# Bank plan and destination fields made between the dense tiles, mix weights made at the end of the dense block

## The diff under test

The fields are made one operation a tile in tiles 33 to 39, and turned and copied in tiles 38 to 44; the plan is cut into 11 parts, one each fourth tile from tile 4. Their stores to `dlrows`, `keytab` and `bank_plan` are issued among the tile loads. `w_out` is loaded in the tile loop. What `mix_weights` did stands at the end of the dense block, without a block of its own; its result is stored to a table `mixtab` in DRAM, and the next block loads it into `mix` and `ksum` ahead of its first use. The PE pipeline of the dense block is fully unrolled (`straight=NT`). The scratch of the moved work lies in `attr`, `pos` and other pieces; the turned fields go to PSUM banks 5 and 6.

```diff
-        bank_rows = used.take(6 * (NS + 1))[0:1].rearrange("p (j n) -> p j n", j=6)
-        ranks = used.take(NS + 1, I32)[0:1]
-        plan = Pieces(spare).take(4 * (NS + 1), I32)[0:1]
+        dst_f, work = used.take(2 * SG * P).rearrange("p (b n) -> p b n", n=P), used.take(2 * SG * P)
+        dst16 = used.take(4 * P).bitcast(BF16).rearrange("p (g n) -> p g n", g=SG)
+        wo = used.take(KC * D).rearrange("p (c n) -> p c n", c=KC)
+        kv, kvT, diag = (used.take(KC * P).rearrange("p (c n) -> p c n", c=KC) for _ in range(3))
+        mixed = pos[:].rearrange("p a b -> p (a b)")[:, 0:KC * D + D]
...
+            def store_fields(t, s, i):
+                if t == FIELDS_AT - 1:
+                    sp.wait_ge(split_ready, SG)
+                    sp.dma_start(wo, w_out.rearrange("(c p) n -> p c n", p=P)).then_inc(wo_in, 16)
+                if t == FIELDS_AT + 2:
+                    sp.wait_ge(rows_ready, 1)
+                    for g in range(SG):
+                        sp.dma_start(dlrows.rearrange("q (k n) -> (q k) n", k=QUAD)[g * P:(g + 1) * P, :], dst16[:, g, :]
+                                     ).then_inc(stored, 16)
+                if t == FIELDS_AT + 6:
+                    sp.wait_ge(fields_ready, 1)
+                    sp.dma_start(keytab[0:1].rearrange("(o n) -> o n", o=1), c.minus_half[0:1, :]).then_inc(stored, 16)
+                    for g in range(SG):
+                        sp.dma_start(key_rows(g), own[:, 2 * g:2 * g + 2, :].rearrange("p e n -> p (e n)")
+                                     ).then_inc(stored, 16)
+                if t == 4 * PLAN_PARTS:
+                    sp.wait_ge(plan_ready, 1)
+                    sp.dma_start(bank_plan, plan).then_inc(stored, 16)
+
+            pipeline(sp, NT, [(0, load), (3, store), (4, store_split), (5, store_fields)], R, straight=NT)
+            sp.wait_ge(mixed_ready, 1)
+            sp.dma_start(mixtab, mixed).then_inc(stored, 16)
...
+            def edge_fields(t, s, i):
+                if t == FIELDS_AT:
+                    done(V.tensor_copy(dst_f, dst_i[:]))
+                    done(V.tensor_scalar(after[:], first_node[:], 1.0, None, ALU.add))
+                if t == FIELDS_AT + 1:
+                    done(V.tensor_tensor(group(dst_f), group(dst_f), wide(first_node[:]), ALU.subtract))
+                if t == FIELDS_AT + 2:
+                    V.tensor_copy(dst16, group(dst_f)).then_inc(rows_ready, 1)
+                if t == FIELDS_AT + 3:
+                    done(V.tensor_scalar(own, dst_f, 0.0, None, ALU.is_ge))
+                if t == FIELDS_AT + 4:
+                    done(V.scalar_tensor_tensor(out=own, in0=dst_f, scalar=float(P), in1=own, op0=ALU.is_lt, op1=ALU.mult))
+                if t == FIELDS_AT + 5:
+                    done(V.tensor_tensor(wide_work, group(dst_f), wide(after[:]), ALU.add))
+                if t == FIELDS_AT + 6:
+                    V.tensor_tensor(group(own), wide_work, group(own), ALU.mult).then_inc(fields_ready, 1)
+                if t == FIELDS_AT + 7:
+                    V.memset(kv, 0.0).then_inc(kv_zero, 1)
+                if FIELDS_AT + 8 <= t < FIELDS_AT + 8 + SG:
+                    if t == FIELDS_AT + 8:
+                        dve.wait_ge(turned, 1)
+                    g = t - FIELDS_AT - 8
+                    n = min(P, NS - g * P)
+                    bank = c.ps[5 + g // 2][:, (g % 2) * 2 * P:(g % 2 + 1) * 2 * P]
+                    V.tensor_copy(dl[:, g * P:g * P + n, :], bank.rearrange("p (e n) -> p n e", e=2)[:, 0:n, :])
+
+            def bank_steps(t, s, i):
+                if t % 4 == 0 and t // 4 - 1 in range(PLAN_PARTS):
+                    plan_banks(V, done, block_row, bank_rows, ranks, plan, t // 4 - 1)
+                    if t // 4 == PLAN_PARTS:
+                        dve.sem_inc(plan_ready, 1)
+
+            pipeline(dve, NT, [(1, feature_map), (0, negative_part), (0, split_attr), (0, edge_fields), (0, bank_steps)],
+                     R, straight=NT)
+
+            dve.wait_ge(kv_used, LAST + 1)
+            dve.wait_ge(kv_zero, 1)
+            V.tensor_copy(sums[:], kv_ps[:, :, P]).then_inc(sums_ready, 1)
+            for hd in range(HEADS):
+                rows = slice(HD * hd % P, HD * hd % P + HD)
+                V.tensor_copy(kv[rows, HD * hd // P, rows], kv_ps[rows, HD * hd // P, rows]).then_inc(kv_ready, 1)
+            dve.wait_ge(sums_ready, 1)
+            for m in range(KC):
+                V.tensor_scalar(diag[:, m, :], c.ident[:], sums[:, m:m + 1], None, ALU.mult).then_inc(diag_ready, 1)
+            dve.wait_ge(kv_turned, 1)
+            V.tensor_copy(kvT, kvT_ps).then_inc(kvT_ready, 1)
             dve.wait_ge(qk_ready, NT)
-            done(V.tensor_copy(dst_f, dst_i[:]))
...
+            dve.wait_ge(mix_made, 1)
+            V.tensor_copy(mixed[:, KC * D:].rearrange("p (c n) -> p c n", c=KC), ksum_ps)
+            V.tensor_copy(mixed[:, 0:KC * D].rearrange("p (c n) -> p c n", c=KC), mix_ps).then_inc(mixed_ready, 1)
...
+            def turn_fields(t, s, i):
+                if t == FIELDS_AT + 5:
+                    pe.wait_ge(rows_ready, 1)
+                    for n in range(2 * SG):
+                        last = nc.tensor.transpose(c.ps[5 + n // 4][:, (n % 4) * P:(n % 4 + 1) * P], dst_f[:, n, :], c.ident[:])
+                    last.then_inc(turned, 1)
+
+            pipeline(pe, NT, [(0, project), (2, sum_kv), (0, turn_fields)], R, straight=NT)
+            pe.wait_ge(kv_ready, HEADS)
+            for m in range(KC):
+                last = nc.tensor.transpose(kvT_ps[:, m, :], kv[:, m, :], c.ident[:])
+            last.then_inc(kv_turned, 1)
             pe.wait_ge(exp_ready, NT)
-            pe.wait_ge(rows_ready, 1)
-            for n in range(2 * SG):
-                last = nc.tensor.transpose(c.ps[n // 4][:, (n % 4) * P:(n % 4 + 1) * P], dst_f[:, n, :], c.ident[:])
-            last.then_inc(turned, 1)
+            pe.wait_ge(diag_ready, KC)
+            for m in range(KC):
+                nc.tensor.matmul(ksum_ps[:, m, :], c.ones[:], diag[:, m, :], start=True, stop=True)
+            pe.wait_ge(kvT_ready, 1)
+            pe.wait_ge(wo_in, 16)
+            for m in range(KC):
+                last = nc.tensor.matmul(mix_ps[:, m, :], kvT[:, m, :], wo[:, m, :], start=True, stop=True)
+            last.then_inc(mix_made, 1)
...
-def mix_weights(nc, c, w_out, mix, ksum):
...
+def plan_banks(V, done, block_row, rows, ranks, plan, part):
+
+    block, new, keep, before, rank, home = rows
     n = NS + 1
...
+    if part == 0:
+        done(V.memset(block[:, NS:n], -1.0))
+        done(V.tensor_copy(block[:, 0:NS], block_row[0:1, 0:NS]))
+        V.memset(new[:, 0:1], 0.0)
+        V.memset(before[:, 0:1], 0.0)
+        done(V.memset(home, 0.0))
+    if part == 1:
+        done(V.tensor_tensor(new[:, 1:n], block[:, 1:n], block[:, 0:NS], ALU.not_equal))
+        done(V.tensor_scalar(keep, new, -1.0, 1.0, ALU.mult, ALU.add))
+    if part == 2:
+        done(V.tensor_tensor(before[:, 1:n], new[:, 1:n], block[:, 0:NS], ALU.mult))
+    if part == 3:
+        done(V.tensor_tensor_scan(rank, new, home, 0.0, ALU.add, ALU.add))
+    if part == 4:
...
+    if part >= 5:
...
+FIELDS_AT = 33
+PLAN_PARTS = 11
...
+            for out, lo in ((mix[:].rearrange("p c n -> p (c n)"), 0), (ksum[:], KC * D)):
+                sp.dma_start(out, mixtab[:, lo:lo + (KC * D if lo == 0 else D)]).then_inc(mix_in, 16)
...
             def attend(t, s, i):
+                if isinstance(t, int) and t == 0:
+                    pe.wait_ge(mix_in, 32)
...
             def normalise_q(t, s, i):
+                if isinstance(t, int) and t == 0:
+                    dve.wait_ge(mix_in, 32)
...
-                mix_weights(nc, c, io["w_out"], mix, ksum)
```

More of the change, by code:

```diff
@@ L599, in project_dense @@
 def project_dense(nc, c, r1, wall, xTtab, qtab, htab, mtab, src, alpha, spare, msg, dst_i, attr, first_node, dl,
-                  attr_parts, dlrows, keytab, block_row, bank_plan):
+                  attr_parts, dlrows, keytab, block_row, bank_plan, w_out, mixtab):
     with ExitStack() as ctx:
@@ L618, in project_dense @@
         q_out = [sem(f"q_out{s}") for s in range(R)]
-        dst_f = neg[:].rearrange("p a (b n) -> p (a b) n", n=P)
         own = dst_i[:].bitcast(F32)
@@ L625, in project_dense @@
         attr_rest = later.take(4 * P)
-        dst16 = attr_rest.bitcast(BF16).rearrange("p (g n) -> p g n", g=SG)
         split = later.take(2 * 3 * 4 * P, BF16).rearrange("p (a b c n) -> p a b c n", a=2, b=3, c=4)
         used = Pieces(attr[:].rearrange("p a n -> p (a n)"))
-        bank_rows = used.take(6 * (NS + 1))[0:1].rearrange("p (j n) -> p j n", j=6)
-        ranks = used.take(NS + 1, I32)[0:1]
-        plan = Pieces(spare).take(4 * (NS + 1), I32)[0:1]
+        dst_f, work = used.take(2 * SG * P).rearrange("p (b n) -> p b n", n=P), used.take(2 * SG * P)
[3 more added lines that the diff above has]
```

(63 more changed lines are left out.)

## The computation

```python
q, k = elu(q) + 1, elu(k) + 1                       # x @ w_qkv, 8 heads of 32
kv = einsum('bnhd,bnhm->bhdm', k, v)
z = 1.0 / (einsum('bnhd,bhd->bnh', q, k.sum(axis=1)) + EPS_ATTN)
out = einsum('bnhd,bhdm,bnh->bnhm', q, kv, z).reshape(B, N, D) @ w_out + b_out
...
amax = segment_max(alpha, dst)                      # graph attention, edges sorted by dst
ex = exp(alpha - amax[dst])
out = segment_sum(h_src * (ex / denom[dst])[..., None], dst)
```

## The kernel as it stood

| what | value |
|---|---|
| time, median of 3 runs | 2838.08 us (2834.68 to 2838.53) |
| the profiled execution's own time, and its span | 2839.95 us, 2837.9 us |
| busy: PE, DVE, ACT, POOL | 82%, 66%, 41%, 41% |
| dense tiles, about 163 to 315 us | one tile each 3.03 us |
| 313 to 350 us | PE busy 5.64 of 37 us, DVE 25.98 of 37 us |
| 350 to 400 us | PE busy 36.23 of 50 us, DVE 35.10 of 50 us |

### One profiled run, no edit

How to read it: one execution, slowest core, us unless ns; L and a number is a source line. 1 busy time by engine, 2 the same in 40 slices (tenths; PEclk the granted TensorE clock), 3 DMA queues, 4 the chain that set the end, 5 groups by cost and what they waited for, 6 DMA issues and landing times. The chain is left out here.

```text
span 2837.9 us, 49212 instructions
## 1 busy us (share of the span) xinstructions
PE 2318.4 (82%) x10496; PEld 1683.9 (59%) x10497; DVE 1873.2 (66%) x4161; ACT 1160.6 (41%) x2656; POOL 1167.4 (41%) x1091
## 2 busy tenths in 40 slices
PE   5699578876887888627999999442999999999997
PEld 3455355655655655416777777341677777777675
DVE  6555588887888987798999998652344433333343
ACT  5355266766667766624443344220111111111111
POOL 1377477777777777303211110484111111111111
PEclk9799789999999999858999999555999999999998
DMA  7789689999998998415999997683222222222221
GB/s 230 211 263 312 211 272 288 293 293 274 292 296 277 304 290 279 126 60 169 297 294 296 293 295 249 235 285 129 31 34 34 34 32 34 32 33 34 34 34 23
DMA packets 301088, 532.24 MB, mean 188 GB/s; under 512 B 47568, under 2 KB 182541, under 8 KB 288189
## 3 DMA queue, kind: packets, MB, share of 16 engines
q1 hardware_dynamic: 227100, 287.53, 33.0%
q0 software_dynamic: 58736, 135.68, 19.0%
q10 hardware_dynamic: 15152, 108.04, 10.0%
HBM read 346.82 MB, written 184.23 MB: 187 GB/s over the span
## 5 line engine op out<-in xcount | busy, mean ns | idle before, releaser
L585 POOL DMA_INDIRECT msg<-htab,big x784 | 749.5, 956 | 290.6 <-issue 235.7
L1071 PE MATMUL banks<-big,onehotT 128*128 x1760 | 510.0, 415 | 44.8 <-DVE eprod L1201 40.6
L1981 POOL DMA_INDIRECT out<-big,node x105 | 163.2, 1554 | 708.7 <-DVE big L2086 701.5
L1531 PE MATMUL banks<-msg,onehot 128*128 128x264 f32 x1760 | 422.5, 394 | 14.7 <-DVE msg L1486 6.4
L1071 PEld LDWEIGHTS banks<-big,onehotT 128*128 128x128 f32 x1760 | 318.1, 201 | 116.8 <-issue 76.8
L2034 PE MATMUL banks<-w,big 128*128 x1680 | 381.5, 380 | 2.4 <-DVE big L2077 2.4
L1201 DVE TENSOR_TENSOR eprod<-banks,enc 128x528 f32<-128x528 f32 x440 | 306.2, 705 | 115.7 <-PE banks L1071 74.1
L2012 PE MATMUL banks<-big 128*128 x840 | 380.3, 596 | 0.4 <-issue 0.2
L1531 PEld LDWEIGHTS banks<-msg,onehot 128*128 128x128 f32 x1760 | 327.2, 191 | 84.9 <-issue 30.4
L2034 PEld LDWEIGHTS banks<-w,big 128*128 128x128 f32 x1680 | 320.3, 191 | 90.9 <-issue 52.4
L1120 ACT ACTIVATE enc<-banks 128x512 f32<-128x512 f32 x440 | 259.1, 592 | 129.2 <-DVE eprod L1201 108.8
(11 more groups left out here) (326 smaller groups left out, 2918.5 us busy)
## 6 DMA issues: line engine op xcount, KB each, us to landing
msg<-mtab SPq DMA_DIRECT2D x440, 264.0 KB, 3.6
mtab<-msg ACTq DMA_DIRECT2D x98, 1056.0 KB, 5.6
dl_all<-dlrows SPq DMA_DIRECT2D x110, 256.0 KB, 6.3
big<-xs SPq DMA_DIRECT2D x105, 132.5 KB, 2.1
msg<-htab,big POOLq DMA_INDIRECT x784, 4.2
big<-in_w1t SPq DMA_DIRECT2D x8, 1024.0 KB, 10.5
w<-in_w2t SPq DMA_DIRECT2D x8, 1024.0 KB, 12.5
att_cols<-attr_parts SPq DMA_DIRECT2D x330, 24.0 KB
```

What stands on the lines that cost most here:

```text
L585: nc.gpsimd.indirect_dma_start(msg[:, slot, k, :], None, htab, bass.IndirectOffsetOnAxis(ap=src[:, t:t + 1], axis=0)).then_inc(gathered, 16)
L1071: last = nc.tensor.matmul(hdst_ps[b][:, e, :], onehotT[:, s % 2, 2 * k + e, :], hrows[:, bass.ds(blk[k], 1), :].rearrange("p o n -> p (o n)"),
L1531: last = nc.tensor.matmul(bank(mine[k]), onehot[:, s, 2 * k + e, :], msg[:, s, 2 * k + e, :], start=False, stop=(e == 1), skip_group_check ...
```

## Timing with the edit

New time over old: 0.9974, so close to no change.

The changed kernel takes 2831.41 us (median of 13 runs, 2828.15 to 2838.09) against 2838.08 us (13 runs) before: a ratio of 0.9974, 95% interval 0.9966 to 0.9983, so 7.4 us less (4.8 to 9.6).

What follows compares the result with a forecast made beforehand. The prediction took a serial VectorE stretch at the dense block's end to bound the kernel there. 15.6 us saved, less about 1 us given back at scoring's start, made 14.6 us less: 2823.5 us, range 2818.5 to 2831.

Steps and rivals of the forecast that it cites:

- the term for the loop: In the dense block's tile loop: eight transposes, 1.94 us, lengthen it by nearly that; last tile ends at about 317.1.
- The serial stretch: Between the last tile's feature map and the next block: 31.1 us, bound by VectorE; next block starts 15.6 us earlier.
- The mix weights: After the last tile: they take as long as in their own block, 6.6 us, ending at about 323.6.
- The store of their table: At the dense block's end: the 384 KB store of mixtab lands at about 327.
- 0.3 for more semaphores: At the dense block's boundary: perhaps 0.3 us on top of the 2.9 us it took before.
- The last store of gathered rows: At the dense block's end: the last mtab store lands at 326.3, almost with mixtab, sharing the DMA; 327.5 taken.
- VectorE's operations of 0.4 to 1.2 us: In the tile loop: some 20 us of added VectorE work mostly fits idle gaps of 1.36 us a tile.
- the other side: In the tile loop: DMA 94% busy gets 1 MB more, VectorE work delays the chain; loop grows 23 us, about 2845.
- The head of the scoring block: At the scoring block's start: loading mix and ksum ahead of the first edge loads gives back about 1 us.
- Nothing later absorbs it: After the dense block: the scoring stage begins earlier by the rest of the saving, leaving 14.6 us less in all.
- The direction: Whole kernel: faster by over 0.2%, chance 0.90; within 0.2%, 0.06; slower by over 0.2%, 0.04.

## Afterwards

### Why the prediction was right in direction and twice too large

The main cause of what was measured: the serial end of the dense block shrank by 18.9 us (31.8 to 12.9), the tile loop grew by 11.8 us (164.2 to 176.0), and the start of the scoring gave back 1.2. That leaves 5.9 us, read from one trace of each kernel, beside 7.4 us (4.8 to 9.6) measured. The largest part of the loop's growth, 7.6 us, came in its last 16 tiles, and the transfers that moved there with the work made nearly all of it: added alone to the old kernel they lost 7.2 us in the same tiles. The step that failed is the term for the loop: "its eight transposes, 1.94 us, lengthen the loop by nearly that". It put the moved transfers at nothing.

- **The serial stretch bounds the kernel there, and most of it goes.** Right. The forecast took 17.5 us off it, the trace 18.9. The mix weights took 6.5 us (6.6 forecast). The store of their table and the block's end together took 5.85 us, where about 7 were forecast; the forecast's parts of that, 3.4 us of landing and 0.3 for more semaphores, had no row behind them, and no run shows them apart. The last store of gathered rows, which was to coincide with this end, landed by its median some 2 us before the table's store was issued, and did not end the block.
- **VectorE's operations of 0.4 to 1.2 us mostly fit its gaps.** Right for the fields. With the stores alone moved behind the loop, and all operations left between the tiles, the last 16 tiles lost 1.3 us. The transposes were in it, and took 1.04 us in place of the 1.94 that they had taken when TensorE came out of idleness. For the parts of the bank plan ahead of tile 34 it stays open, as below.
- **The loop grows by 2 us, the transposes alone.** Wrong: 11.8. Of it 7.6 us came in tiles 34 to 49. The old kernel with nothing but transfers of these sizes added lost 7.2 us in the same tiles and became slower, ratio 1.0022 (1.0009 to 1.0036). The prediction had these bytes, 1 MB and 3.3 us by bandwidth, only in its case for the other side, together with VectorE's work; it was the transfers without that work which cost in these tiles.
- **How a megabyte costs 7 us.** The 3.3 us by bandwidth do not give it; what counts here is how late the next load comes. SyncE issues the load of a tile behind a store that waits for VectorE; without the extra stores tile 45's load would have gone at about 298.8, 6.2 us before TensorE wants it. Loads took a median of 3.8 us to land in the last tiles before the change. Five stores to the key table put ahead of it took 3.15 us to issue, and the load behind them took 6.0 us to land: TensorE waited 3.0. It then ran the next tile's eight matmuls at a granted clock of 0.50, 4.51 us for 2.75. Both together are the 4.8 us that the loop loses between tiles 43 and 45. The other 2.8 of the 7.6 us were lost by tile 41, where the transposes (1.04 us) and waits for tile loads of 1.30 and 0.73 us stand. With the stores issued one a tile, the same bytes and all else of the change lost 3.0 us in the 16 tiles, and TensorE was busy 14.00 of 14 us with the DMA share at 1.00. With the stores to the key table issued by ScalarE they lost 5.2: order in the queue is not all of it, and how much the crowded DMA engines add was not isolated.
- **What stays open.** 4.2 us were lost before tile 34, where none of the moved stores was issued, 3.4 of them in two steps at tiles 12 and 20, at waits for tile loads that the old kernel has too (there 2.87 and 3.36 us, now 3.00 and 4.70). The eight matmuls behind them took 5.49 and 5.16 us, in the old kernel 4.53 and 4.28. The five kernels traced with the plan's parts on VectorE between the tiles were 2.8 to 5.1 us behind by tile 33; the two without them beside the old one, 0.9 and 1.8. That points to the plan's parts. But these are single profiles, the old kernel with only TensorE's loop unrolled also waited 4.69 us at tile 20, and how the plan's operations would delay loads was not isolated.
- **The head of the scoring block gives back about 1 us.** Right: 1.2. **"Nothing later absorbs it."** Not shown either way. The block's length is not steady enough to say: from its first operation to its last product's start it took 844.6 us before and 841.3 after, and between 840 and 849 in the other kernels, with the same code in it. Differences of 1 to 3 us between two variants are lost in that.
- **The other side.** The case against the forecast named the full DMA in the tile loop, the right place, and let the loop grow by 23 us, most of it VectorE's work. The loop grew by half of that, and what was shown of it was the transfers, 7.2 us.
- **The direction held, and in part two misses cancelled.** The end won 1.4 us more than forecast, which hides that much of the 9.8 us by which the loop's growth was missed; the sign held as the 18.9 us won at the end exceed the 11.8 lost in the loop.

### What to carry to other kernels

Work moved from a serial end into a loop brings its transfers along. Ask of each where it stands in the issuing queue, and what the next load of the loop has in hand, its issue to its use less its landing (here 6.2 less some 4 us). Issue such stores one a turn or behind the loop: with the burst the last 16 tiles lost 7.6 us, with one store a tile 3.0, and with the stores behind the loop 1.3, though the end then grew by 3.0. In the whole kernel's time these three could not be told apart. And a wait of the bounding engine may cost more than its length, as TensorE's clock fell with it.

### What the runs showed of the hardware

- A DMA wait of 1.78 us left TensorE at a granted clock of 1.00. Waits of 2.75 and 2.82 us were followed by clocks of 0.51 and 0.50, and eight matmuls of 4.53 and 4.51 us for 2.75. The wait's length alone does not settle it: in the old kernel with the transfers added, one of 3.63 us was followed by 2.84 us at a clock of 1.00 and one of 2.50 us by 4.54, and in the changed kernel one of 3.00 us by 5.49.
- Eight 128x128 transposes took 1.94 us after 4.9 us of idleness and 1.04 us amid the loop.
